# Expert matrix products in three reduced passes, modulation columns in two jobs, x in single runs, and a new order of all jobs

### What is the reference?

```python
x = L0_attn_x                                    # (2, 1024, 256) float32
mod = (silu(L0_c) @ L0_wmod).reshape(2, 6, 1, 256)
sa, ca, ga, sb, cb, gb = (mod[:, i] for i in range(6))
ga, gb = (sign(g) * max(abs(g), 0.25) for g in (ga, gb))
h = layernorm(x) * (1 + ca) + sa
# attention: 16 heads of 128, one shared key and value head
xn = layernorm(h) * g_norm
q, (k, v) = xn @ Wq, split(xn @ Wkv)
out = softmax(4 * l2norm(16 * q) @ (4 * l2norm(k)).T) @ v
x = x + ga * layernorm(out @ Wout) * g_out
h = layernorm(x) * (1 + cb) + sb
# experts: 8, two chosen for each row; gate and up are 176 wide
y1 = h @ w1[e].T                                 # 256 -> 352
y2 = (silu(y1[:, :176]) * y1[:, 176:]) @ w2[e].T # 176 -> 256
x = x + gb * sum_over_2_chosen(weight * y2)
```

### What does the change do?

The expert products go over to float32r in three passes (high by high, high by low, low by high), as the scores have them. The high part of the weights is loaded by GpSimd's DMA queue; ScalarE writes its negative to a second buffer, and a second load of the same weights is added into it, which leaves the low part. `hT` and `aT` get a low part from VectorE. The modulation columns for scale and shift are two loads and two jobs instead of one, each pair of x tiles arrives as one run of 2 KB for each partition, and all lists of jobs and banks are new.

```diff
-HALVED = ("kv", "kt", "qp", "qt")
+HALVED = ("kv", "kt", "qp", "qt", "at")
-POOL_ORDER = ["a0", "a1", "q00", "a2", "k0", "q01", "k1", "k2", "q10", "k3", "q11", "k4", "q20", "q21", "q30", "q31", "c0", "d0", "c1", "d1"]
+POOL_ORDER = ["a0", "a1", "q00", "a2", "k0", "q01", "k1", "k2", "q10", "q11", "k3", "k4", "wh0", "wh1", "q20", "q21", "wh2", "wh3", "q30", "q31",
+              "c0", "wl0", "d0", "vh", "wl1", "wl2", "wl3", "vl", "c1", "d1"]
...
-         32: ["z30", "z31", "wo30", "wo31", "wo32", "wo33", "up1", "up2", "at00", "up3", "at01", "down00", "ht1", "at02", "down01", "lg1", "up4", "down02", "up5", "up6", "at10", "up7", "at11", "down10", "at12", "down11", "down12"]}
+         32: ["z30", "z31", "wo30", "wo31", "wo32", "wo33", "up1", "up2", "at00", "up3", "down00", "ht1", "lg1", "at01", "up4", "at02", "up5", "down01", "up6", "down02", "at10", "at11", "up7", "down10", "at12", "down11", "down12"]}
...
+ACT_MID = {0: ["qt11"], 1: ["kt4"], 9: ["oc0"], 10: ["qt20", "qt21"], 13: ["qp30"], 26: ["ht0", "wn2"]}
+ACT_AT = {1: ["qp21"], 12: ["wn0"], 15: ["qp31"], 17: ["oc1"], 18: ["wn1", "qt30"], 22: ["qt31"], 25: ["oc2"], 26: ["ex0"], 27: ["wn3", "vn"],
+          29: ["hh0"]}
...
+DVE_AT = {0: ["qs20"], 7: ["s0"], 9: ["y0", "wo00", "wo01"], 15: ["s1", "qs30", "qs31"], 17: ["y1", "wo10", "wo11"], 18: ["wo13", ">c0"],
...
             sp.dma_start(small[:, :], consts).then_inc(dma_small, 16)
             load_x(0)
-            load_mod(0)
+            load_first_mod(1, dma_scale)
+            load_first_mod(0, dma_mod[0])
             sp.dma_start(wkv_sb[:, :, :].rearrange("p k f -> p (k f)"), wkv).then_inc(dma_wkv, 16)
+            load_x(1)
             load_wq(0)
-            load_x(1)
             load_wq(1)
...
+            def load_w1_high(i):
+                if i == 0:
+
+                    for job in ("xt4", "kt4", "kv4", "vr4", "mod1", "mod2"):
+                        pool.wait_ge(ready(job), nth(job))
+                pool.dma_start(w1_piece(HI, i), w1[i, :, :]).then_inc(dma_w1_hi[i], 16)
+
+            def load_w1_low(i):
+                pool.wait_ge(w1_negated, i + 1)
+                pool.dma_start(w1_piece(LO, i), w1[i, :, :], accum_op=ALU.add).then_inc(dma_w1_lo[i], 16)
...
+            def negate_w1(i):
+
+                act_e.wait_ge(dma_w1_hi[i], 16)
+                nc.scalar.activation(w1_lo[:, i, :, :, :].rearrange("p k e f -> p (k e f)"),
+                                     w1_hi[:, i, :, :, :].rearrange("p k e f -> p (k e f)").bitcast(F32), ACT.Copy, scale=-1.0).then_inc(w1_negated, 1)
...
+                elif kind == "hl":
+                    t = int(n)
+                    dve.wait_ge(h_high, t + 1)
+                    nc.vector.tensor_tensor(hT_lo[:, t, :, :], hT[:, t, :, :], hT_hi[:, t, :, :], ALU.subtract).then_inc(h_low, 1)
+                elif kind == "at":
+                    r = slice(4 * int(n[1]), min(4 * int(n[1]) + 4, RT))
+                    low_part(job, aT_lo[:, r, :].rearrange("p r q -> p (r q)"), aT[:, r, :].rearrange("p r q -> p (r q)"))
...
-                pe.wait_ge(dma_w1[i], 16)
-                pe.wait_ge(free(f"ht{t}"), nth(f"ht{t}"))
+                pe.wait_ge(dma_w1_lo[i], 16)
+                pe.wait_ge(h_low, t + 1)
                 for e in range(2):
                     for k in range(KC):
-                        mm = pe.matmul(pS[n % 2][:, e, 0:2 * INNER], hT[:, t, k, :], w1_sb[:, i, k, e, :], start=(k == 0), stop=(k == KC - 1))
+                        for q, (h_part, w_part) in enumerate(((hT_hi, w1_hi), (hT_hi, w1_lo), (hT_lo, w1_hi))):
+                            mm = pe.matmul(pS[n % 2][:, e, 0:2 * INNER], h_part[:, t, k, :], w_part[:, i, k, e, :],
+                                           start=(k == 0 and q == 0), stop=(k == KC - 1 and q == 2))
...
                 for r in range(4 * i, min(4 * i + 4, RT)):
-                    mm = pe.matmul(pO[:, t, 0:D], aT[:, r, :], w2_sb[:, r, :], start=(r == 0), stop=(r == RT - 1))
+                    for q, (a_part, w_part) in enumerate(((aT, w2_hi), (aT, w2_lo), (aT_lo, w2_hi))):
+                        mm = pe.matmul(pO[:, t, 0:D], a_part[:, r, :], w_part[:, r, :], start=(r == 0 and q == 0), stop=(r == RT - 1 and q == 2))
```

More of the change, by code:

```diff
@@ L79 @@
 UNITS = ((0,), (1,), (2, 3), (4, 5), (6, 7))
-POOL_ORDER = ["a0", "a1", "q00", "a2", "k0", "q01", "k1", "k2", "q10", "k3", "q11", "k4", "q20", "q21", "q30", "q31", "c0", "d0", "c1", "d1"]
-ROOTS = [name for name in POOL_ORDER if name[0] != "q"]
+POOL_ORDER = ["a0", "a1", "q00", "a2", "k0", "q01", "k1", "k2", "q10", "q11", "k3", "k4", "wh0", "wh1", "q20", "q21", "wh2", "wh3", "q30", "q31",
+              "c0", "wl0", "d0", "vh", "wl1", "wl2", "wl3", "vl", "c1", "d1"]
+ROOTS = [name for name in POOL_ORDER if name[0] in "akcd"]
@@ L96 @@
[L96 to L109, removed]
@@ L112, in block_program @@
-def block_program(nc, x, wq, wkv, wout, g_out, w1, w2, wmod, consts, sums, out):
+PE_START = ["zeroa4", "ca", "cs", "xt0", "zerob1", "zeroc1", "me0", "wm", "vr0", "xt1", "qp00", "me1", "qp01", "kv0", "xt2", "vr1", "kv1", "kv2",
+            "vr2", "qt00", "xt3", "qp10", "qp11", "vr3", "xt4", "qt01", "kv3", "kt0", "kt1", "vr4", "kv4", "qt10", "mod1", "mod2", "kt2", "kt3",
+            "qp20"]
+PE_FIRST = ["qt11", "kt4"]
+PE_MID = {10: ["wo00", "wo01"], 11: ["wo02"], 12: ["qp30"], 17: ["wo10", "wo11"], 18: ["qt30", "wo13"], 21: ["qt31"], 25: ["ht0"],
+          26: ["wo20", "wo21"], 27: ["wo22", "wo23"], 30: ["up0"]}
@@ new lines @@
+PE_AT = {0: ["qp21"], 9: ["qt20", "qt21"], 11: ["wo03"], 14: ["qp31"], 17: ["wo12"], 25: ["lg0"],
+         32: ["z30", "z31", "wo30", "wo31", "wo32", "wo33", "up1", "up2", "at00", "up3", "down00", "ht1", "lg1", "at01", "up4", "at02", "up5", "down01", "up6", "down02", "at10", "at11", "up7", "down10", "at12", "down11", "down12"]}
+ACT_START = ["xt0", "gw", "xg0", "za2", "xt1", "qp00", "qp01", "kv0", "xt2", "kv1", "za3", "qt00", "kv2", "xt3", "vh0", "qp10", "za4", "qp11",
+             "qt01", "xt4", "vh1", "kt0", "kv3", "kt1", "vh2", "xg1", "kv4", "qt10", "mod1", "vh3", "vh4", "kt2", "kt3", "mod2", "qp20"]
@@ new lines @@
+ACT_MID = {0: ["qt11"], 1: ["kt4"], 9: ["oc0"], 10: ["qt20", "qt21"], 13: ["qp30"], 26: ["ht0", "wn2"]}
+ACT_AT = {1: ["qp21"], 12: ["wn0"], 15: ["qp31"], 17: ["oc1"], 18: ["wn1", "qt30"], 22: ["qt31"], 25: ["oc2"], 26: ["ex0"], 27: ["wn3", "vn"],
+          29: ["hh0"]}
+ACT_END = ["oc3", "silu0", "silu1", "silu2", "at00", "silu3", "ht1", "hh1", "at01", "ex1", "silu4", "at02", "silu5", "silu6", "at10", "at11",
+           "silu7", "at12"]
+DVE_START = ["zo0", "cs", "sr", "ca", "st2", ">a1", "me0", "zo1", "<a1", "st3", "vr0", "st4", "ws", "me1", ">a2", ">k0", "vr1", "qs00", "<a2", "<k0",
+             ">k1", "vr2", "qt00", ">k2", "ks0", "vl0", "<k1", "ks1", "qs01", "<k2", "vr3", "ks2", "qt01", "qs10", "kt0", "vr4", "vl1", "vl2", ">k3",
+             "qs11", ">k4", "<k3", "ks3", "<k4", "ks4", "vl3", "qt10", "vl4", "kt1", "kt2", "kt3", "rows", "qt11", "kt4"]
@@ new lines @@
+DVE_MID = {7: ["qs21"], 9: ["qt20", "qt21"], 11: ["wo02", "wo03"], 18: ["wo12"], 19: ["<c0"], 20: ["<d0"], 25: ["lg0"], 26: ["wo22", "wo23"],
+           28: ["hl0"]}
+DVE_AT = {0: ["qs20"], 7: ["s0"], 9: ["y0", "wo00", "wo01"], 15: ["s1", "qs30", "qs31"], 17: ["y1", "wo10", "wo11"], 18: ["wo13", ">c0"],
+          19: ["qt30", "x0", ">d0"], 21: ["qt31"], 23: ["s2", "m0"], 25: ["y2", "rw0", "wo20", "wo21"]}
+DVE_END = ["z30", "z31", "wo30", "wo31", "wo32", "wo33", ">c1", "gated0", "gated1", "<c1", "x1", ">d1", "at00", "<d1", "m1", "gated2", "gated3",
+           "hl1", "lg1", "rw1", "at01", "gated4", "gated5", "at02", "gated6", "at11", "at10", "out0", "gated7", "at12", "out1"]
@@ L113, in block_program @@
+def block_program(nc, x_wide, wq, wkv, wout, g_out, w1, w2, wmod, consts, sums, out):
     ctx = ExitStack()
@@ L196, in block_program, with over @@
[L196 to L204, removed]
+        def over(*groups):
+            for group in groups:
+                held = ExitStack()
+                made = [sb(*t[:3], held) for t in group]
+                held.close()
+                yield made
@@ new lines, in block_program @@
+        (wq_sb, xT), (act, aT, aT_lo, o_sb) = over(
+            (("wq_sb", [P, 4, KC, BANK], F32), ("xT", [P, KC, N], F32)),
+            (("act", [P, TILES, ROWS], F32), ("aT", [P, RT, P], F32R), ("aT_lo", [P, RT, P], F32R), ("o_sb", [P, TILES, D], F32)))
+        sb("keep_queries", [P, 4 * KC * BANK + KC * N])
+        (x_rest, z, kn, wmod_sb, _, wkv_sb, wkv_centred, silu_rows, mean_of), (w1_hi, w1_lo) = over(
+            (("x_rest", [P, KT - TILES, D], F32), ("z", [P, KT, D], F32), ("kn", [P, KT, DH], F32), ("wmod_sb", [P, 3, KC, BANK], F32),
+             ("keep_early", [P, KC * N], F32), ("wkv_sb", [P, KC, 2 * DH], F32), ("wkv_centred", [P, KC, 2 * DH], F32),
+             ("silu_rows", [P, KC, P], F32), ("mean_of", [P, P], F32)),
+            (("w1_hi", [P, 4, KC, 2, 2 * INNER], F32R), ("w1_lo", [P, 4, KC, 2, 2 * INNER], F32R)))
```

(80 more changed lines are left out.)

44 lines of the change are left out of this document (7 added, 37 removed), and 6 rows, old and new, of the table JOB_BANKS.

### What did one profiled run look like?

The page is one execution under the profiler, slowest core; times in us unless marked ns, Lnnn a source line. Parts: engine busy times, 40 slices in busy tenths (PEclk is TensorE's granted clock), DMA queues, the critical chain, the costliest instruction groups (busy, mean ns, idle before and its releaser), DMA issues.

```text
span 189.3 us, 2460 instructions; the slowest of 8 cores (186.2 to 189.3 us)
## 1 busy us (share of the span) xinstructions
PE 180.3 (95%) x782; PEld 135.2 (71%) x782; DVE 149.4 (79%) x313; ACT 107.8 (57%) x220; POOL 40.0 (21%) x66
## 2 busy tenths in 40 slices
PE   6979799999999999999999999999999989999993
PEld 3555658576888888867778788877876756786682
DVE  2548567979999978999998999999999878923231
ACT  3155877698686679446683476666557050453330
POOL 0112846600896000006830023000000001100000
PEclk9999999999999999999999999999999999999999
DMA  3998871006991000000000000000000000000000
GB/s 74 288 323 225 278 304 55 0 0 201 273 372 74 0 3 4 2 3 0 0 9 0 0 3 0 0 3 4 0 3 2 0 0 0 0 3 0 0 28 28
DMA packets 6284, 12.12 MB, mean 64 GB/s; under 512 B 2560, under 2 KB 4096, under 8 KB 6144
## 3 DMA queue, kind: packets, MB, share of 16 engines
q1 hardware_dynamic: 6272, 11.98, 20.2%
HBM read 11.66 MB, written 0.31 MB: 63 GB/s over the span
## 4 chain that ended last, share of the span: by engine, by line
PE 56%; DVE 24%; DMA 10%; SPq 4%; issue 4%; ACT 1%; DVEq 0%
PE pS L1047 12%; PE pO L1069 12%; PE pS L1012 10%; DMA wq_sb<-in_wq 8%; DVE plo L854 7%; DVE psums L864 6%; PE pO L1023 5%; DVE acc L717 4%; PE pY L956 3%; PE pX L978 2%; PE pY L978 1%; DVE z_turned L690 1%; DMA z_back<-sums 1%; SPq L302 1%; SPq L305 1%
## 5 line engine op out<-in xcount | busy, mean ns | idle before, releaser
L1047 PE MATMUL pS<-qT,kT 128*128 128x512 f32 x192 | 50.1, 397 | 0.0
L535 ACT ACTIVATE phi<-pS 128x1024 fp32r<-128x1024 f32 x32 | 33.1, 1034 | 29.3 <-PE pS L1047 29.1
L1047 PEld LDWEIGHTS pS<-qT,kT 128*128 128x128 f32 x192 | 35.8, 188 | 8.7 <-issue 1.0
L854 DVE TENSOR_TENSOR plo<-p,phi 128x1024 fp32r<-128x1024 f32 x32 | 39.0, 1220 | 2.2 <-ACT p L541 1.6
L1069 PE MATMUL pO<-phi,v 128*128 128x512 f32 x128 | 37.0, 411 | 0.0
L541 ACT ACTIVATE p<-pS 128x1024 f32<-128x1024 f32 x32 | 33.1, 1035 | 0.0
L864 DVE TENSOR_TENSOR psums<-psums,p 128x1024 f32<-128x1024 f32 x24 | 29.2, 1218 | 0.1
L1069 PEld LDWEIGHTS pO<-phi,v 128*128 128x128 f32 x128 | 23.9, 188 | 5.7 <-ACT phi L535 0.5
L363 POOL TENSOR_TENSOR root_y<-root_v,pool_c 128x2 f32<-128x2 f32 (+2 forms) x12 | 10.7, 898 | 76.5 <-DVE root_v L589 74.8
L1069 PE MATMUL pO<-plo,v 128*128 128x512 f32 x64 | 20.0, 394 | 0.3 <-DVE plo L854 0.3
L1012 PE MATMUL pS<-w_sb,hT 128*128 128x352 f32 x64 | 20.0, 460 | 0.0
(11 more groups left out here) (189 smaller groups left out, 247.3 us busy)
## 6 DMA issues: line engine op xcount, KB each, us to landing
w_sb<-in_w SPq DMA_DIRECT2D x4, 704.0 KB, 9.6
wq_sb<-in_wq SPq DMA_DIRECT2D x4, 512.0 KB, 12.7
wout_sb<-in_wout SPq DMA_DIRECT2D x4, 512.0 KB, 18.1
wmod_sb<-in_wmod SPq DMA_DIRECT2D x3, 512.0 KB, 12.7
w_sb<-in_w SPq DMA_DIRECT2D x1, 1408.0 KB, 14.2
x_rest<-in_x SPq DMA_DIRECT2D x3, 256.0 KB, 9.7
x_own<-in_x SPq DMA_DIRECT2D x1, 256.0 KB, 4.4
wkv_sb<-in_wkv SPq DMA_DIRECT2D x1, 256.0 KB, 6.7
```

What stands on the lines that cost most here:

```text
L535: nc.scalar.activation(phi[:, t % 3, :].rearrange("p (c n) -> p c n", c=CH), src, ACT.Exp, scale=16.0).then_inc(phi_ready, 1)
L854: nc.vector.tensor_tensor(plo[:, t % 2, :], p32[:, t % 3, :], phi[:, t % 3, :], ALU.subtract).then_inc(plo_ready, 1)
L1047: mm = pe.matmul(pS[t % 2][:, c, :], kT[:, a, j * P:(j + 1) * P], qT[:, g % 2, m, c * BANK:(c + 1) * BANK], start=(s == 0), stop=(s == 2))
```

### What were the times without the change?

| what | value |
|---|---|
| time, median of 3 runs | 192.03 us (190.95 to 216.78) |
| time of the profiled execution | 191.06 us |
| its span, slowest core | 189.3 us (cores 186.2 to 189.3) |
| PE (TensorE) busy | 180.3 us, 95% |
| DVE (VectorE) busy | 149.4 us, 79% |
| ACT (ScalarE) busy | 107.8 us, 57% |
| POOL (GpSimd) busy | 40.0 us, 21% |
| `up` products (line 1012) | 64 records, 20.0 us busy |
| `down` products (line 1023) | 44 records, 10.3 us busy |
| chain that ended last | PE 56%, DVE 24%, DMA 10% |

### Faster or slower?

Run time went down by 0.63%.

| | before | after |
|---|---|---|
| time, median | 191.55 us (190.93 to 216.78, 12 runs) | 190.47 us (189.71 to 193.1, 12 runs) |
| ratio after / before, 95% interval | | 0.9937 [0.9909, 0.9965] |
| time of the profiled execution | 191.06 us | 190.39 us |
| span of the slowest core | 189.3 us | 188.6 us |
| middle of the eight cores' spans | 187.9 us | 187.9 us |

The changed kernel is 0.6% faster, about 1.2 us. The middle core won nothing: the slowest core came closer to the others. Single executions far above the median, such as the one of 216.78 us, are in a slower state and not in the ratio.

The account below looks back on a forecast made before the run. The prediction took TensorE to bound the tail and VectorE to be nearly full in the steps. From 191.5: - 4.8 + 1 - 0.5 + 1 + 0.5 = 188.7 us; it predicted 188.6 us, range 184.8 to 192.2.

Parts of the forecast that it names:

- the likeliest class (within 2%): Whole kernel: a time within 2% of before, chance 0.50, against 0.40 for faster by over 2% and 0.10 for slower.
- the charge of 1 us on the attention steps: Steps: ScalarE gets 8.4 us of negations, half about step 27, where VectorE is nearly full; 1 us counted lost.
- The price of a pass: Expert products on TensorE: a float32r pass takes 0.16 us at 352 columns and 0.125 us at 256; loads just hide.
- The strongest way to a slower kernel: Experts: weight loads don't hide, passes take 0.26 and 0.22 us, 11 us more, about 203 us; slower had chance 0.10.
- 4.8 us less for the experts: Tail on TensorE: eight up jobs 3.6 us less, down products 1.2 us less.
- 1 us back for the low parts: Tail: last products wait for a copy and a subtraction, second tile's hT for two more operations; about 1 us lost.
- 0.5 us less in the start: Start: the earlier x pair can take 0.5 us of the 1.25 us wait for query weights.
- 0.5 us more where step 0 may wait for a query root: Step 0: it may wait for a query root behind two GpSimd loads, 0.5 us lost.

### Why the gain was less than half of the forecast

The forecast was 188.6 us (1.5% less); 190.47 us was measured (0.6% less, interval 0.3 to 0.9%). It lay in the range, its direction and the likeliest class (within 2%) held, but the gain was forecast at more than double its size. **The step that failed is the charge of 1 us on the attention steps, put on ScalarE's negations: steps 16 to 31 (of 32) became 2.6 us longer, and the main cause is the new order of jobs, which leaves VectorE idle in a stretch that it bounds.** The new order of the tail, which had no term in the sum, cost 1.35 us more.

- **The price of a pass, from rows of other shapes: right.** Forecast were 0.16 us at 352 columns and 0.125 us at 256 (its own rule, by columns plus 0.014 us, gives 0.12 for the latter); the trace after shows 12 passes in 1.91 us and 12 in 1.44 us, so 0.160 and 0.120 us. Weight loads hide: their records are 0.188 to 0.192 us long and the passes still follow each other in 0.120 us. The strongest way to a slower kernel, loads in a row with the products, did not happen.
- **What the tail gains: the passes as forecast, the new order of the tail left out.** Forecast was 4.8 us less for the experts and 1 us back for the low parts, which the last products and the second tile's hT wait for: 3.8 us net. By the measured prices the products of the tail are 4.8 us shorter (seven up jobs at 0.45 us, 3.2 us, and the down products at 9.5 less 7.9 us; the eighth up job stands in step 30). From the last sum to the end the kernel takes 36.0 us instead of 38.3, 2.3 us less, so 2.5 us are lost, not 1. With the new order but plain float32 experts the tail took 39.65 us. So three passes with all their side work are worth 3.65 us there, which leaves 1.1 us for the low parts, as forecast; and the new order of the tail costs 1.35 us with the same arithmetic. In the changed kernel TensorE waits 0.78 us for the first gate, which stands behind the second tile's root on VectorE (before, it stood ahead of it), 0.55 us for the second tile's hT and 0.28 us for a low part. In a run in which VectorE did the gate first, the tail was 0.5 us shorter.
- **Steps 16 to 31: the step of the sum that failed.** Forecast was 1 us for ScalarE's negations, on the ground that VectorE is nearly full there. Measured is 2.6 us, from 58.0 to 60.6 us between the first exponential of step 16 and the last sum, and 3.05 us without the 0.45 us that the cheaper up job in step 30 saves. It is not ScalarE: with plain experts, so without negations, added loads and low parts, the same stretch took 60.7 us, and in the changed kernel neither VectorE nor TensorE waits for ScalarE there, on any core. **The main cause is the new order of jobs on VectorE, which bounds most of that stretch and now stands idle in it**: twice for a GpSimd root that it reads too early (0.44 and 0.47 us), and for the softmax sums, which each group of heads stores to device memory and fetches back (0.7 to 0.9 us at the second return on six of eight cores, 0.2 to 0.9 us at the third on four). With VectorE's reads of the two roots put later the root waits went and the stretch fell to 59.5 us, and to 58.5 us on the two cores that waited for no return. Where the added loads were out of the way of the third return as well it fell to 58.4 us, against 58.0 before. What is left may lie with TensorE: in all kernels of the new order it waits 1.4 to 1.7 us there for the first tile's normalised rows, which VectorE now makes behind the partial sums of the third group, against 0.3 to 0.4 us before, and with VectorE's waits gone it has most of the chain; no run removed this wait alone. The rows of the last steps before said it: VectorE 11.53 of 12.00 us busy. I charged that to ScalarE's jobs and did not ask what a moved VectorE job would wait for.
- **The order has a reason.** With the old places back in steps 16 to 29 and the passes kept, the stretch took 60.2 us and the wait at the third return grew to 1.4 to 1.8 us on five cores. The loads of the expert weights were under way then; in the run with these loads moved to earlier steps no core waited at that place. The new order alone costs 2.7 us, the side work in the old order 2.2, both together 2.6. There a negation did hold up an exponential, as the prediction had it, and TensorE waited 1.2 us for it, but off the chain that ended last.
- **The start and steps 0 to 15: near in number, by luck.** Forecast was 0.5 us less in the start, from an earlier pair of x tiles that takes part of the wait for query weights, and 0.5 us more where step 0 may wait for a query root behind two GpSimd loads. The first exponential came later, not earlier: at 39.9 instead of 38.9 us on the middle core and at 41.1 instead of 40.5 us on the latest. The wait for query weights (0.8 to 1.7 us on four cores) did go, but it is gone with the old loads of x too; and a query projection of 1.72 us now stands ahead of the first scores on TensorE, which is a likely reason for the later start, not an isolated one. The query root did come late: VectorE waits 0.93 us for it on all eight cores. Even so the steps 0 to 15 took 51.2 instead of 52.4 us, for which the sum had no term and which no run takes apart; they stay at 51.2 us with plain experts and with the old loads of x, which points at the order of jobs. Together the latest core reaches step 16 at 92.3 instead of 92.9 us and the middle core at 91.1 instead of 91.35.
- **The loads of x carry the measured gain.** With the old loads, and everything else new, the first exponential came 1.4 us later on the middle and 2.1 us later on the latest core, and the kernel took 191.65 us, no faster than before (ratio 1.0022, interval 0.9987 to 1.0057).
- **The sum.** On the middle core -0.25 + 2.6 - 2.3 is about 0 us, and the middle span stayed at 187.9 us. The slowest span fell by 0.7 us, from 189.3 to 188.6. Both slowest cores have their first exponential at 40.1 us; from there the one after the change is 1.3 us shorter to step 16, 2.7 us longer to the last sum and 2.1 us shorter to the end. The cores lie closer together at the first exponential (1.6 instead of 2.8 us), mostly because the early ones come later, and the slowest core is what is timed.

What stays open: why the second return takes longer after the change (5.3 against 4.6 us on core 5), with no large load under way. Cores that stood apart in time from most of the others did not wait for it, which points at many cores fetching at once. That was not isolated: with the roots late and the added loads early, three cores fetched within 0.5 us of each other and did not wait, while two others, 0.1 us apart, waited 0.8 and 0.9 us.

### What carries over to other kernels?

A cheaper matrix product is worth its time only where TensorE bounds; before placing its side jobs, list for each stretch the engine that bounds it and, for every job that it reads from another engine or from device memory, how much of its own work lies between sending and reading. A small transfer that the path waits for was held up by large loads in every run in which they met: place large loads, added ones above all, by the moments of the small ones, and look at all cores and at all such moments, since moving the loads from one return only moved the collision to another. Compare orders with and without the feature they were made for, since either may pay only with the other.

### What did the runs show of the hardware that was not expected?

- A round trip of a few KB through device memory took 4.5 to 5.7 us at the second return, with no large load under way, and 16.4 us (65.5 to 81.9 us on one of the two slowest cores) when loads of 704 KB each were on the other queue. One hop of 16 KB landed after 8.4 instead of 1.4 us, a fetch of 4 KB after 6.8 us, where the median of the four is 1.9 us. The Trainium skill, page "DMA: Bandwidth & Descriptors", section "Queues, rings and completion order", says that an SDMA engine takes turns between queues and finishes a whole packet of one before it switches. The traces agree in kind: the small transfer gets through, late; its share per turn can't be read from them.
- A wait of 5.0 us on one small transfer cost more than itself: with VectorE's reads of the roots put later TensorE had 0.06 us of work in 4 us, its clock was granted at half (1.2 GHz), and steps 28 to 31 took 7 us longer than on the quickest cores. The Trainium skill, page "TensorE: Matmul & The Clock Gate", section "What's actually happening", calls half clock the default that activity lifts; the rows agree, with the clock at 0.50 after the idle time and at 1.00 once TensorE had been busy again.
- The changed kernel stands near that edge: one of its 12 runs, the one of 193.1 us, has a core with a mean clock of 0.981 and a span of 191.3 us; what that core waited for is not shown.
- GpSimd's one-column power took 1.43 and 1.50 us among the steps and 0.56 us in the tail, and before the change 1.40, 1.47 and 0.54 us. Its steps of the query roots (128 rows of 4) took 0.19 to 0.20 us at 30.7 to 31.7 us and 1.04 to 1.06 us at 48.2 to 51.5 us, while VectorE worked without a gap. The reason was not isolated.
